# A graph network on one core: the inverse counts of the relation stage gathered from memory by GpSimd

## The chip, the cores and the metric

The kernel runs on 1 core of a Trainium2 chip. The metric is the device time of one execution in microseconds (us). The core has five engines that run their own instruction queues in order: TensorE (matrix products, written to eight PSUM banks), VectorE, ScalarE, GpSimd and SyncE (SP). SP and GpSimd also issue the DMAs of the stage looked at here. Engines wait for one another on semaphores.

## The reference, cut to what matters

Four graph layers run one after another on 1250 nodes of 1024 features and 20000 edges (`src`, `dst`, and a type 0 to 7). Each normalizes x, applies relu, and adds its output to x. The change touches the third, a relational layer with a gate:

```
out = x @ root + bias
for r in range(8):
    mask   = (edge_type == r)
    sums   = segment_sum(x[src] * mask[:, None], dst, 1250)
    cnt    = segment_sum(mask, dst, 1250)
    mean   = sums / maximum(cnt, 1.0)[:, None]
    out    = out + mean @ weight[r]
u = out
z = concatenate([u, x]) @ w_gate + b_gate
h = tanh(u) * z + x * (1 - z)
```

The kernel uses that mean @ weight is a sum over edges: with y[n, r] = x[n] @ weight[r] for each node and type, node d receives y[src, type] / max(cnt[d, type], 1) for each of its edges. The factor 1 / max(cnt, 1) of an edge is its inverse count. The whole is in float32; products are made from a high and a low part of each operand (three products: high-high, high-low, low-high).

## The kernel before

`relations_phase` holds this stage. Nodes are padded to 10 blocks (NT) of 128. Edges were sorted into quads by an earlier stage: a quad is 4 groups (QT) of 128 edges whose targets lie in one block. There are 49 quads (NQ), so 196 groups (LT). For each listed edge, `meta` holds the row of y that it reads, its target's place in the block (0 to 127, 256 for padding) and its type (8 for padding). `bq` holds each quad's block.

**Slots.** The stage is one loop of 200 slots (SLOTS), written out for every engine: s = 10 w + b. Weight w is one half (512 columns) of one of the matrices, b the node block. In a slot TensorE makes one product of 24 matmuls of 512 columns (L1858 to L1860): 8 pieces of 128 features by three part products. Slots 0 to 159 make y: w = 0 to 7 the first halves of the eight types, 8 to 15 the second halves. ScalarE copies the product out (L1585) and SP writes it to the table y0 or y1 in memory (L1538), through three buffers.

**Weights.** Pieces come by SP's DMAs into four staging buffers (L1511), ScalarE makes the high part (L1579), VectorE the low part (L1653). High and low parts have one buffer each. So the eight pieces of the next matrix are split in the last slot of a matrix (b = 9): piece k once TensorE has used old piece k, and pieces 4 to 7 are loaded only once pieces 0 to 3 are split. These splits stand in ScalarE's and VectorE's queues behind everything else that the loop gives those engines in that slot.

**Counts.** In slots 10 to 26 VectorE makes one-hots of each quad's targets and types (L1657, L1659), TensorE multiplies them (L1800), and VectorE adds the result into `cnt` [128, 10 blocks, 8 types] (L1673). In slot 29 `inverses` takes the maximum with 1 and the reciprocal, and splits it into three bf16 parts, `inv3`, whose sum is the float32 value.

**Each edge's inverse count.** This is the part around the change. From slot 30 (W0) on, one quad per slot, slots 30 to 78:
- VectorE, `pick`: one-hots again, and the block's three-part table copied into `inv_q` (L1689).
- TensorE, `turn_one_hots`, after the slot's product: the four 128x128 one-hots times the identity (L1808). ScalarE, `turned`: cast into `ohT` (L1591). It is in ScalarE's queue behind the copy of the previous y and ahead of the weight splits.
- TensorE, `weights`, a slot later: four products of `ohT` with `inv_q`, 24 columns each (L1817). VectorE, `weights`, again a slot later in its own queue: multiply with the type one-hots (L1694) and sum (L1696) into `weigh` [128, 196].

**Aggregation.** GpSimd waits until all of y0 is in memory (slot 79's write) and gathers 128 rows of 2 KB per group (L1561) into 8 buffers, that is two quads; from the third quad on it waits for the quad two back to be used. The sums of the first half run in slots 83 to 158, those of the second half in slots 163 to 198. For each group ScalarE multiplies by `weigh` for the high part (L1601), VectorE makes the low part (L1710), and TensorE adds them up by target with one-hots (L1827, L1828); VectorE adds a quad's sum to x (L1720).

SP's queue in a slot holds, in this order: the next matrix's loads (b = 2: pieces 0 to 3; b = 9: pieces 4 to 7), then the write of that slot's y.

Of the kernel before, what the change touches and what calls it, by code (L numbers as in the profile page):

```python
# [4 lines left out]
F32 = mybir.dt.float32  # L5
# [7 lines left out]
P = 128  # L13
# [8 lines left out]
R = 8  # L22
# [1421 lines left out]
def relations_phase(nc, a, t, cst, X, ps, st, keep):  # L1444
# [3 lines left out]
    with Phase(nc) as ctx:  # L1448
        def sb(name, shape, dt=F32):
            return ctx.enter_context(nc.sbuf_tensor("r_" + name, shape, dt))  # L1450
# [1 line left out]
        def sem(name):  # L1452
            return ctx.sem("r_" + name)

        ident, ident16, along, bq = cst["ident"], cst["ident16"], cst["along"], keep["bq"]
        st.begin(ctx, "r2")

        WN = 2 * R + 4
# [15 lines left out]
        def quads_at(spot):  # L1474
# [7 lines left out]
        got = sb("got", [P, GB, HALF], F32R)  # L1482
        g_hi = sb("g_hi", [P, QT, HALF], F32R)
        one_hot = sb("one_hot", [P, 2, QE], F32R)
        oh, oht, ohT = sb("oh", [P, 2, QE], F16), sb("oht", [P, 2, QT * R], F16), sb("ohT", [P, QE], BF16)
        meta, dl = sb("meta", [P, LT, REC], I32), sb("dl", [P, LT])
        weigh = sb("weigh", [P, LT])
        cnt, rest = sb("cnt", [P, NT, R]), sb("rest", [P, NT, R])
        inv3, inv_q = sb("inv3", [P, NT, 3 * R], BF16), sb("inv_q", [P, 2, 3 * R], BF16)
        picked = sb("picked", [P, QT, 3, R])  # L1490
        bias = sb("bias", [P, HALF])

        s_h, s_turned, s_hi, s_lo, s_h2out = sem("h_ready"), sem("h_turned"), sem("hT_hi"), sem("hT_lo"), sem("h2_out")
# [2 lines left out]
        s_meta, s_split, s_bias, s_u0 = sem("list_in"), sem("list_split"), sem("gate_bias_in"), sem("bias_in")  # L1496
        s_chain = sem("v_chain")
        s_oh, s_cmm, s_cadd = sem("one_hots"), sem("counted"), sem("counts_added")
        s_oh2, s_ohps, s_ohT, s_invq, s_wmm, s_weigh = (sem(n) for n in (
            "one_hots_again", "one_hots_turned", "turned_out", "inverse_picked", "weights_done", "weights_read"))  # L1500
        s_got, s_onehot, s_ghi, s_glo, s_agg, s_u = [sem(f"got{i}") for i in range(GB)], sem("agg_one_hots"), sem("got_hi"), sem("got_lo"), sem("sums_done"), sem("u_added")
        block = ctx.enter_context(nc.Block())

# [1 line left out]
        def _(sp):  # L1505
# [13 lines left out]
            for s in range(SLOTS):  # L1519
                w, b = divmod(s, NT)  # L1520
                if w == 0:
                    sp.wait_ge(s_h, b + 1)
                    sp.dma_start(t["h2"][b * P:(b + 1) * P, :], X[:, b, :]).then_inc(s_h2out, 16)
                if w == 1:
                    if b == 0:
                        sp.wait_ge(s_h2out, 16 * NT)
                        sp.wait_ge(s_turned, 2 * NT)
                    sp.dma_start(X[:, b, :], row_broadcast(a["L2_gnn_bias"], D)).then_inc(s_u0, 16)
                if w + 1 < WN and b == 2:
                    for k in range(WS):  # L1530
                        w_load((w + 1) * KD + k)
                if w + 1 < WN and b == NT - 1:
                    for k in range(WS, KD):
                        w_load((w + 1) * KD + k)
                if s < RS:
                    sp.wait_ge(s_yev, s + 1)
                    table = t[f"y{w // R}"].rearrange("(n r) c -> n r c", r=R)
                    sp.dma_start(table[b * P:(b + 1) * P, w % R, :], y[:, s % YB, :]).then_inc(s_yout[s % YB], 16)  # L1538
                elif w >= 2 * R + 2:
                    if w == WN - 1 and b == 0:  # L1540
                        sp.wait_ge(s_dev, 3 * NT)
                        sp.dma_start(bias[:, :], row_broadcast(a["L2_gnn_b_gate"][HALF:D], HALF)).then_inc(s_bias, 16)
                    sp.wait_ge(s_dev, s - RS + 1)
                    n = s - 2 * NT
                    sp.dma_start(t["zx"][b * P:(b + 1) * P, (w % 2) * HALF:(w % 2 + 1) * HALF], y[:, n % YB, :]).then_inc(s_yout[n % YB], 16)
# [3 lines left out]
        @block.gpsimd  # L1549
        def _(pool):  # L1550
            pool.wait_ge(s_meta, 16)
            for f in range(2):
                for u in range(YB):
                    pool.wait_ge(s_yout[u], 16 * len(range(u, (f + 1) * R * NT, YB)))
# [10 lines left out]
        def _(act):  # L1565
# [18 lines left out]
                    act.wait_ge(s_yout[s % YB], 16 * (s // YB))  # L1584
                nc.scalar.activation(y[:, s % YB, :], ps[s % 4][:, :], ACT.Copy).then_inc(s_yev, 1)  # L1585

            def turned(i):
                act.wait_ge(s_ohps, i + 1)
                if i >= 1:
                    act.wait_ge(s_wmm, i)  # L1590
                nc.scalar.activation(ohT[:, :], ps[6][:, :], ACT.Copy).then_inc(s_ohT, 1)  # L1591

            def part(n):
                for j in range(QT):
                    slot, e = (n % 2) * QT + j, (n % NQ) * QT + j
                    act.wait_ge(s_got[slot], 16 * (n // 2 + 1))
                    if n >= 1 and j == 0:
                        act.wait_ge(s_agg, n)
                    if n < NQ and j == 0:
                        act.wait_ge(s_weigh, n + 1)  # L1600
                    nc.scalar.activation(g_hi[:, j, :], got[:, slot, :].bitcast(F32), ACT.Copy, scale=weigh[:, e:e + 1]).then_inc(s_ghi, 1)  # L1601

            st.scalar(act)
# [9 lines left out]
            for s in range(SLOTS):  # L1613
# [4 lines left out]
                    hT(b + 2)  # L1618
                if s >= 1 and s - 1 < RS:
                    y_out(s - 1)  # L1620
                if W0 <= s < W0 + NQ:
                    turned(s - W0)
                for x in range(2):
                    for n in quads_at(2 * s + x):
                        part(n)
# [5 lines left out]
        def _(dve):  # L1631
# [43 lines left out]
            def inverses():  # L1675
                dve.wait_ge(s_cadd, NQ)
                link(nc.vector.tensor_scalar_max(cnt[:, :, :], cnt[:, :, :], 1.0))
                link(nc.vector.reciprocal(rest[:, :, :], cnt[:, :, :]))
                for j in range(3):
                    link(nc.vector.tensor_copy(inv3[:, :, j * R:(j + 1) * R], rest[:, :, :]))  # L1680
                    if j < 2:
                        link(nc.vector.tensor_tensor(rest[:, :, :], rest[:, :, :], inv3[:, :, j * R:(j + 1) * R], ALU.subtract))

            def pick(i):
                blk = nc.vector.value_load(bq[0:1, i:i + 1], min_val=0, max_val=NT - 1)
                if i >= 2:
                    dve.wait_ge(s_wmm, i - 1)
                one_hots(i, i % 2).then_inc(s_oh2, 1)
                nc.vector.tensor_copy(inv_q[:, i % 2, :], inv3[:, bass.ds(blk, 1), :].rearrange("p b r -> p (b r)")).then_inc(s_invq, 1)  # L1689

            def weights(i):
                dve.wait_ge(s_oh2, i + 1)
                dve.wait_ge(s_wmm, i + 1)
                link(nc.vector.tensor_tensor(picked[:, :, :, :], ps[7][:, 0:QT * 3 * R].rearrange("p (t j r) -> p t j r", j=3, r=R),  # L1694
                                             oht[:, i % 2, :].rearrange("p (t r) -> p t r", r=R).unsqueeze(2).to_broadcast([P, QT, 3, R]), ALU.mult))
                link(nc.vector.tensor_reduce(weigh[:, i * QT:(i + 1) * QT], picked[:, :, :, :].rearrange("p t j r -> p t (j r)"), axis=AX.X, op=ALU.add))  # L1696
                nc.vector.sem_inc(s_weigh, 1)

            def agg_one_hot(n):
                i = n % NQ  # L1700
# [45 lines left out]
            dve.wait_ge(s_meta, 16)  # L1746
            nc.vector.memset(cnt[:, :, :], 0.0)
            link(nc.vector.tensor_copy(dl[:, :], meta[:, :, 1]))
            due = -1
            for s in range(SLOTS):  # L1750
                w, b = divmod(s, NT)
# [8 lines left out]
                        count(i)  # L1760
                if s == W0 - 1:
                    inverses()
                if 0 <= s - W0 - 2 < NQ:
                    weights(s - W0 - 2)
                if 0 <= s - W0 < NQ:
                    pick(s - W0)
                if s == R * NT:
                    dve.wait_ge(s_u0, 16 * NT)
                for x in range(2):
# [14 lines left out]
        def _(pe):  # L1784
# [9 lines left out]
            def count(i):  # L1794
# [4 lines left out]
                for j in range(QT):  # L1799
                    last = nc.tensor.matmul(ps[4 + u][:, 0:R], oh[:, u, j * P:(j + 1) * P], oht[:, u, j * R:(j + 1) * R], start=(j == 0), stop=(j == QT - 1))  # L1800
                last.then_inc(s_cmm, 1)

            def turn_one_hots(i):
                pe.wait_ge(s_oh2, i + 1)
                if i >= 1:
                    pe.wait_ge(s_ohT, i)
                for j in range(QT):
                    last = nc.tensor.matmul(ps[6][:, j * P:(j + 1) * P], oh[:, i % 2, j * P:(j + 1) * P], ident16[:, :], start=True, stop=True)  # L1808
                last.then_inc(s_ohps, 1)

            def weights(i):
                pe.wait_ge(s_ohT, i + 1)
                pe.wait_ge(s_invq, i + 1)
                if i >= 1:
                    pe.wait_ge(s_weigh, i)
                for j in range(QT):
                    last = nc.tensor.matmul(ps[7][:, j * 3 * R:(j + 1) * 3 * R], ohT[:, j * P:(j + 1) * P], inv_q[:, i % 2, :], start=True, stop=True)  # L1817
                last.then_inc(s_wmm, 1)

            def sums(n):  # L1820
                pe.wait_ge(s_onehot, n + 1)
# [22 lines left out]
            for s in range(SLOTS):  # L1844
# [26 lines left out]
                for i in range(3 * (s - C0), 3 * (s - C0) + 3):  # L1871
                    if 0 <= i < NQ:
                        count(i)
                if 0 <= s - W0 - 1 < NQ:
                    weights(s - W0 - 1)
                if 0 <= s - W0 < NQ:
                    turn_one_hots(s - W0)
                for n in quads_at(2 * s + 1):
                    sums(n)

# [322 lines left out]
def gnn_kernel(nc, a, out, stop=None):  # L2203
# [3 lines left out]
    t = {"xl": nc.dram_tensor("t_xl", [NP, XL], F32, kind="Internal").ap(),  # L2207
         "xr": nc.dram_tensor("t_xr", [NP, 2 * HID], F32, kind="Internal").ap(),
         "list": nc.dram_tensor("t_list", [LT * P, REC], I32, kind="Internal").ap(),
         "y0": nc.dram_tensor("t_y0", [NP * R, HALF], F32, kind="Internal").ap(),  # L2210
         "y1": nc.dram_tensor("t_y1", [NP * R, HALF], F32, kind="Internal").ap(),
         "counts": nc.dram_tensor("t_counts", [NP, NP], F32, kind="Internal").ap(),
# [61 lines left out]
```

## Time and profile before

| | us |
|---|---|
| median of 3 runs | 3086.51 |
| the 3 runs | 3076.10, 3086.51, 3086.78 |
| the profiled execution | 3077.39 |
| its span, first to last instruction | 3075.7 |

The granted TensorE clock over the span is 0.923 of full speed. The profile is of one execution: TensorE matmuls are busy 2516.6 us, VectorE 1737.8, ScalarE 1012.1, GpSimd 830.2. The relation stage lies between about 1269 and 2690 us. Names with r_ are its tiles, t_ are tables in memory, `bank` is PSUM; PEld is the load of the stationary operand, SPq SP's DMA queue. Of a row's name "out<-in" is what is written and read. The matmul's duration in a row (389 ns) includes its pipeline; two of 512 columns start 0.225 us apart.

### The profile page before, as it was taken

The numbers are of one execution on the slowest core, as the hardware profiler recorded it, in microseconds if no ns is written. First come the engines' busy times: TensorE is split into PE (matmuls) and PEld (weight loads), VectorE is DVE, ScalarE is ACT, GpSimd is POOL, SyncE is SP. The second block draws the span as 40 slices with busy tenths as digits, with TensorE's granted clock in tenths as the row PEclk, the third lists the DMA queues.
The fourth block names the chain that finished last, engine by engine and source line by source line (L and its number), as shares of the span: only waits on it lengthen the run. The fifth ranks groups of instructions, "written<-read, shape, count | busy, mean of one in ns | idle before, by whom it ended". The sixth has DMA issues, their size and how long they took to land. (4 is left out here: it accounts for less than half of the span.)

```text
span 3075.7 us, 38275 instructions
## 1 busy us (share of the span) xinstructions
PE 2516.6 (82%) x13652; PEld 1931.0 (63%) x13652; DVE 1737.8 (57%) x2766; ACT 1012.1 (33%) x1986; POOL 830.2 (27%) x790
## 2 busy tenths in 40 slices
PE   4465566624969889798999999999999998898989
PEld 2344355512446567676777787777777766676877
DVE  5767899987941199433232234444445776666331
ACT  0221255514444442411222234333333444322210
POOL 0000477710055077000000023333333555500000
PEclk9777688856989999899999999999999999999999
DMA  3000355524345422342212145545554566555023
GB/s 96 0 16 21 104 152 146 144 27 129 101 144 141 139 48 75 127 151 76 83 69 83 69 155 165 168 157 180 166 161 152 176 185 182 171 181 212 1 99 122
DMA packets 199300, 367.16 MB, mean 119 GB/s; under 512 B 36364, under 2 KB 97539, under 8 KB 198983
## 3 DMA queue, kind: packets, MB, share of 16 engines
q1 hardware_dynamic: 147248, 223.69, 21.8%
q0 software_dynamic: 47904, 137.89, 16.6%
q10 hardware_dynamic: 3958, 3.14, 0.5%
q8 instruction: 109, 1.79, 0.2%
q14 instruction: 81, 0.66, 0.1%
HBM read 266.96 MB, written 96.14 MB: 118 GB/s over the span
## 5 line engine op out<-in xcount | busy, mean ns | idle before, releaser
L1561 POOL DMA_INDIRECT r_got<-t_y,r_meta x392 | 383.1, 977 | 1064.3 <-DMA t_y<-r_y 598.3
L1858 PE MATMUL bank<-r_w_hi,r_hT_hi 128*128 128x512 f32 x1600 | 636.0, 398 | 27.4 <-DVE r_w_lo L1653 23.2
L1859 PE MATMUL bank<-r_w_lo,r_hT_hi 128*128 128x512 f32 x1600 | 625.7, 391 | 0.0
L1860 PE MATMUL bank<-r_w_hi,r_hT_lo 128*128 128x512 f32 x1600 | 625.7, 391 | 0.0
L1710 DVE SCALAR_TENSOR_TENSOR r_got<-r_got,r_weigh,r_g_hi 128x512 fp32r<-128x512 f32 x392 | 273.2, 749 | 195.6 <-ACT r_g_hi L1601 194.5
L1858 PEld LDWEIGHTS bank<-r_w_hi,r_hT_hi 128*128 128x128 f32 x1600 | 301.7, 189 | 103.6 <-DVE r_w_lo L1653 24.6
L1860 PEld LDWEIGHTS bank<-r_w_hi,r_hT_lo 128*128 128x128 f32 x1600 | 301.6, 189 | 64.4
L1859 PEld LDWEIGHTS bank<-r_w_lo,r_hT_hi 128*128 128x128 f32 x1600 | 302.1, 189 | 59.5
L708 POOL DMA_INDIRECT m_gl<-t_xl,lsrc x208 | 224.3, 1078 | 395.1 <-POOLq L66 332.0
L1601 ACT ACTIVATE r_g_hi<-r_got,r_weigh 128x512 fp32r<-128x512 f32 x392 | 257.8, 715 | 178.3 <-PE bank L1828 125.8
L1222 POOL DMA_INDIRECT t_list<-rec,cell x160 | 212.5, 1328 | 334.2 <-issue 241.1
L1585 ACT ACTIVATE r_y<-bank 128x512 f32<-128x512 f32 x160 | 95.3, 595 | 391.3 <-PE bank L1860 391.3
L1653 DVE TENSOR_TENSOR r_w_lo<-r_stage,r_w_hi 128x512 fp32r<-128x512 f32 x160 | 106.8, 691 | 166.6 <-ACT r_w_hi L1579 166.4
L1827 PE MATMUL bank<-r_g_hi,r_one_hot 128*128 128x512 f32 x392 | 165.1, 421 | 26.0 <-DVE r_got L1710 25.4
L1828 PE MATMUL bank<-r_got,r_one_hot 128*128 128x512 f32 x392 | 154.1, 393 | 0.0
L1579 ACT ACTIVATE r_w_hi<-r_stage 128x512 fp32r<-128x512 f32 x160 | 99.1, 631 | 109.5 <-DMA r_stage<-in_L_gnn_weight_dram 65.3
L1020 PE MATMUL bank<-u_one_c,u_one_r 128*128 128x320 f16 x208 | 56.7, 354 | 93.0 <-DVE u_one_c L943 56.1
L1827 PEld LDWEIGHTS bank<-r_g_hi,r_one_hot 128*128 128x128 f32 x392 | 73.7, 188 | 78.7 <-DVE r_got L1710 58.9
L613 PE MATMUL bank<-e_in_tile,e_prod 128*128 128x208 f16 x170 | 53.5, 347 | 75.6 <-DVE e_prod L495 75.6
L1720 DVE TENSOR_TENSOR x<-x,bank 128x512 f32 x98 | 67.3, 687 | 74.8 <-PE bank L1828 72.6
L1591 ACT ACTIVATE r_ohT<-bank 128x512 bf16<-128x512 f32 x49 | 29.3, 597 | 227.5 <-PE bank L1808 227.5
L1209 DVE CUSTOM_DVE_ANT_0 a_prod<-h,a_vec 128x1024 f32<-128x1024 f32 x20 | 24.6, 1229 | 138.5 <-ACT h L1199 138.2
(367 smaller groups left out, 4398.8 us busy)
## 6 DMA issues: line engine op xcount, KB each, us to landing
t_y<-r_y SPq DMA_DIRECT2D x160, 256.0 KB, 2.1
r_stage<-in_L_gnn_weight_dram SPq DMA_DIRECT2D x128, 256.0 KB
t_tiles<-u_pairs SPq DMA_DIRECT2D x52, 320.0 KB, 2.5
a_c_in<-t_tiles SPq DMA_DIRECT2D x128, 130.0 KB
m_xrq<-t_xr SPq DMA_DIRECT2D x208, 64.0 KB
t_x<-x SPq DMA_DIRECT2D x20, 512.0 KB, 6.0
t_counts<-a_c_out SPq DMA_DIRECT2D x64, 100.0 KB
q_p<-t_counts SPq DMA_DIRECT2D x10, 640.0 KB
```

What stands on the lines that cost most here:

```text
L708: pool.indirect_dma_start(out=gl[:, n % NG, i, :], out_offset=None, in_=t["xl"][:, :], in_offset=bass.IndirectOffsetOnAxis(ap=lsrc[:, 4 * ...
L1222: pool.indirect_dma_start(out=t["list"][:, :], out_offset=bass.IndirectOffsetOnAxis(ap=keep["cell"][0:EP, c:c + 1], axis=0), in_=keep["rec ...
L1561: pool.indirect_dma_start(out=got[:, slot, :].bitcast(F32), out_offset=None, in_=t[f"y{f}"][:, :], in_offset=bass.IndirectOffsetOnAxis(ap= ...
L1579: nc.scalar.activation(w_hi[:, n % KD, :], stage[:, n % WS, :], ACT.Copy).then_inc(s_whi, 1)
L1601: nc.scalar.activation(g_hi[:, j, :], got[:, slot, :].bitcast(F32), ACT.Copy, scale=weigh[:, e:e + 1]).then_inc(s_ghi, 1)
L1653: nc.vector.tensor_tensor(w_lo[:, n % KD, :], stage[:, n % WS, :], w_hi[:, n % KD, :].bitcast(F32), ALU.subtract).then_inc(s_wlo, 1)
L1710: nc.vector.scalar_tensor_tensor(out=got[:, slot, :], in0=got[:, slot, :].bitcast(F32), scalar=weigh[:, e:e + 1], in1=g_hi[:, j, :].bitcas ...
L1827: nc.tensor.matmul(ps[4 + n % 2][:, :], lhs, g_hi[:, j, :], start=(j == 0), stop=False)
L1828: last = nc.tensor.matmul(ps[4 + n % 2][:, :], lhs, got[:, (n % 2) * QT + j, :], start=False, stop=(j == QT - 1))
L1858: nc.tensor.matmul(ps[s % 4][:, :], hT_hi[:, k, rows], w_hi[:, k, :], start=(k == 0), stop=False)
L1859: nc.tensor.matmul(ps[s % 4][:, :], hT_hi[:, k, rows], w_lo[:, k, :], start=False, stop=False)
L1860: last = nc.tensor.matmul(ps[s % 4][:, :], hT_lo[:, k, rows], w_hi[:, k, :], start=False, stop=(k == KD - 1))
```

## The change

The three-part table, the turned one-hots and their products are gone. `inverses` now keeps one float32 tile `inv`. Behind slot 29's y and ahead of slot 30's, SP writes it to a new table `t_inv` in memory, 10240 values, one for each node and type. At the stage's start `name_pairs` computes for all 196 groups at once the place in that table of each edge's (target, type) pair: the quad's block times 1024 + the place in the block times 8 + the type, with padding held to the block's last entry. GpSimd, at the head of its queue, waits for the list, the pairs and the table, and then issues 196 indirect DMAs, each of 128 single values, into the columns of `weigh`. The message gathers stand behind them. ScalarE waits for all 196 ahead of the first quad instead of one by one.

The core of the diff (left out are tiles, semaphores, and the calls of the removed functions in the loops of ScalarE, VectorE and TensorE, which go with them):

```
# sync
+                if s == W0:
+                    sp.wait_ge(s_inv, 1)
+                    sp.dma_start(t["inv"].rearrange("(b p r) a -> p b (r a)", p=P, r=R), inv[:, :, :]).then_inc(s_invout, 16)
# gpsimd
             pool.wait_ge(s_meta, 16)
+            pool.wait_ge(s_pair, 1)
+            pool.wait_ge(s_invout, 16)
+            for e in range(LT):
+                pool.indirect_dma_start(out=weigh[:, e:e + 1], out_offset=None, in_=t["inv"][:, :],
+                                        in_offset=bass.IndirectOffsetOnAxis(ap=pair_at[:, e:e + 1], axis=0)).then_inc(s_weigh, 16)
# scalar
-            def turned(i):
-                act.wait_ge(s_ohps, i + 1)
-                if i >= 1:
-                    act.wait_ge(s_wmm, i)
-                nc.scalar.activation(ohT[:, :], ps[6][:, :], ACT.Copy).then_inc(s_ohT, 1)
-                    if n < NQ and j == 0:
-                        act.wait_ge(s_weigh, n + 1)
+                    if n == 0 and j == 0:
+                        act.wait_ge(s_weigh, 16 * LT)
# vector: inverses
-                link(nc.vector.reciprocal(rest[:, :, :], cnt[:, :, :]))
-                for j in range(3):
-                    link(nc.vector.tensor_copy(inv3[:, :, j * R:(j + 1) * R], rest[:, :, :]))
-                    if j < 2:
-                        link(nc.vector.tensor_tensor(rest[:, :, :], rest[:, :, :], inv3[:, :, j * R:(j + 1) * R], ALU.subtract))
-            def pick(i): ...
-            def weights(i): ...
+                nc.vector.reciprocal(inv[:, :, :], cnt[:, :, :]).then_inc(s_inv, 1)
+            def name_pairs():
+                link(nc.vector.scalar_tensor_tensor(out=pair[:, :], in0=dl[:, :], scalar=float(R), in1=meta[:, :, 2], op0=ALU.mult, op1=ALU.add))
+                link(nc.vector.tensor_scalar(pair[:, :], pair[:, :], float(P * R - 1), None, ALU.min))
+                nc.vector.scalar_tensor_tensor(out=pair_at[:, :].rearrange("p (i t) -> p i t", t=QT), in0=bq[:, :].unsqueeze(2).to_broadcast([P, NQ, QT]), scalar=float(P * R),
+                                               in1=pair[:, :].rearrange("p (i t) -> p i t", t=QT), op0=ALU.mult, op1=ALU.add).then_inc(s_pair, 1)
# vector: ahead of the loop
             link(nc.vector.tensor_copy(dl[:, :], meta[:, :, 1]))
+            name_pairs()
# tensor
-            def turn_one_hots(i): ...
-            def weights(i): ...
```

## Rows read from the trace of the kernel before

**Rows 1.** The page, part 1: busy time, share of the span, instructions.
```profile
PE 2516.6 (82%) x13652; PEld 1931.0 (63%) x13652; DVE 1737.8 (57%) x2766; ACT 1012.1 (33%) x1986; POOL 830.2 (27%) x790
```
**Rows 2.** Waits, 1471 to 1791: engine, line, waited for: us, times, longest.
```profile
ACT r_ohT L1591 <- PE bank L1808: 227.5, 49, 5.3
DVE r_picked L1694 <- PE bank L1817: 149.9, 41, 6.4
```
**Rows 3.** Stretches: length, busy of PE, PEld, DVE, ACT, POOL, clock, DMA share, GB/s.
```profile
1471.32:1790.52 319.20, 300.64 (x1593) 237.52 (x1593) 92.98 (x283) 76.86 (x139) 0.00 (x0) 0.99 0.21 75
1477.09:1524.07 46.98, 46.98 (x260) 37.74 (x258) 9.81 (x35) 8.68 (x16) 0.00 (x0) 1.00 0.20 68
1524.07:1542.61 18.54, 13.95 (x68) 10.58 (x66) 7.83 (x18) 6.77 (x12) 0.00 (x0) 0.91 0.25 86
1589.60:1607.53 17.93, 12.83 (x68) 9.38 (x66) 8.04 (x19) 6.77 (x12) 0.00 (x0) 1.00 0.26 88
1654.52:1672.32 17.80, 14.32 (x69) 10.40 (x66) 8.04 (x19) 6.75 (x12) 0.00 (x0) 0.90 0.26 90
1719.30:1737.37 18.07, 12.99 (x68) 9.27 (x66) 8.12 (x19) 6.76 (x12) 0.00 (x0) 1.00 0.26 87
...
1790.52:1796.05 5.53, 5.53 (x29) 4.58 (x26) 3.80 (x7) 2.35 (x4) 0.00 (x0) 1.00 0.38 129
1849.50:1855.41 5.91, 5.61 (x26) 4.35 (x24) 2.73 (x4) 3.13 (x5) 1.89 (x2) 1.00 0.79 231
...
1796.05:1806.93 10.88, 10.88 (x50) 9.01 (x48) 0.00 (x0) 1.20 (x2) 7.61 (x8) 1.00 0.63 193
```
**Rows 4.** Timeline, changes of weights: start, length, engine, line, operation, [idle before].
```profile
1530.64 0.60 ACT L1591 ACTIVATE r_ohT<-bank 128x512 bf16<-128x512 f32 x1 [5.25 <-PE bank L1808]
1531.13 2.18 ACT L1579 ACTIVATE r_w_hi<-r_stage 128x512 fp32r<-128x512 f32 x4
...
1532.63 0.47 PE L1858 MATMUL bank<-r_w_hi,r_hT_hi 128*128 128x512 f32 x1 [2.02 <-DVE r_w_lo L1653]
...
1785.57 2.53 ACT L1579 ACTIVATE r_w_hi<-r_stage 128x512 fp32r<-128x512 f32 x4
...
1786.96 2.23 SPq L1511 DMA_DIRECT2D r_stage<-in_L_gnn_weight_dram  x4
...
2269.45 0.50 PE L1858 MATMUL bank<-r_w_hi,r_hT_hi 128*128 128x512 f32 x1 [1.36 <-DVE r_w_lo L1653]
```
**Rows 5.** Timeline of VectorE, start of the relation stage.
```profile
1269.03 0.21 DVE L1748 CAST r_dl<-r_meta 128x196 f32<-128x196 int32 x1
1269.91 1.29 DVE L1648 TENSOR_TENSOR r_hT_lo<-bank,r_hT_hi 128x512 fp32r<-128x512 f32 x2 [0.67 <-ACT r_hT_hi L1572]
```
**Rows 6.** Timeline: the reciprocal on VectorE, and SP's queue in slot 30.
```profile
1455.08 0.65 DVE L1678 RECIPROCAL r_rest<-r_cnt 128x80 f32<-128x80 f32 x1
...
1474.71 9.90 SPq L1538 DMA_DIRECT2D t_y<-r_y  x3
```
**Rows 7.** GpSimd's indirect DMAs: durations, groups, landing, a stretch, the first message gather.
```profile
L1561 POOL DMA_INDIRECT r_got<-t_y,r_meta x392: 940/946/1462, 1796.9 to 2674.2; - x196
...
DMA to landing us min/median/max: 3.2/3.8/7.9
...
L708 POOL DMA_INDIRECT m_gl<-t_xl,lsrc x208 | 224.3, 1078 | 395.1 <-POOLq L66 332.0 <-issue 63.1
...
L1222 POOL DMA_INDIRECT t_list<-rec,cell x49: 1182/1187/2493, 1143.8 to 1226.6; - x49
...
1143.50:1228.00 84.50, 77.91 (x389) 63.58 (x389) 81.31 (x92) 24.15 (x22) 67.36 (x49) 1.00 0.28 70
...
1796.91 0.98 POOL L1561 DMA_INDIRECT r_got<-t_y,r_meta  x1 [569.08 <-DMA t_y<-r_y]
```
**Rows 8.** Timeline of ScalarE, its first work on gathered messages.
```profile
1807.62 2.56 ACT L1601 ACTIVATE r_g_hi<-r_got,r_weigh 128x512 fp32r<-128x512 f32 x4
```
**Rows 9.** Line L1653, 1791 to 2700: min/median/max ns, first and last start.
```profile
L1653 DVE TENSOR_TENSOR r_w_lo<-r_stage,r_w_hi x92: 682/692/696, 1790.5 to 2597.6; 128x512 fp32r<-128x512 f32 x92
```

More of the change, by code:

```diff
@@ L1453, in sem @@
             return ctx.sem("r_" + name)
-        ident, ident16, along, bq = cst["ident"], cst["ident16"], cst["along"], keep["bq"]
+        ident, along, bq = cst["ident"], cst["along"], keep["bq"]
         st.begin(ctx, "r2")
@@ L1484, in relations_phase @@
         one_hot = sb("one_hot", [P, 2, QE], F32R)
-        oh, oht, ohT = sb("oh", [P, 2, QE], F16), sb("oht", [P, 2, QT * R], F16), sb("ohT", [P, QE], BF16)
+        oh, oht = sb("oh", [P, 2, QE], F16), sb("oht", [P, 2, QT * R], F16)
         meta, dl = sb("meta", [P, LT, REC], I32), sb("dl", [P, LT])
         weigh = sb("weigh", [P, LT])
-        cnt, rest = sb("cnt", [P, NT, R]), sb("rest", [P, NT, R])
-        inv3, inv_q = sb("inv3", [P, NT, 3 * R], BF16), sb("inv_q", [P, 2, 3 * R], BF16)
-        picked = sb("picked", [P, QT, 3, R])
+        cnt, inv = sb("cnt", [P, NT, R]), sb("inv", [P, NT, R])
+        pair, pair_at = sb("pair", [P, LT]), sb("pair_at", [P, LT], I32)
         bias = sb("bias", [P, HALF])
@@ L1498, in relations_phase @@
         s_oh, s_cmm, s_cadd = sem("one_hots"), sem("counted"), sem("counts_added")
-        s_oh2, s_ohps, s_ohT, s_invq, s_wmm, s_weigh = (sem(n) for n in (
-            "one_hots_again", "one_hots_turned", "turned_out", "inverse_picked", "weights_done", "weights_read"))
+        s_pair, s_inv, s_invout, s_weigh = sem("pairs_named"), sem("inverses"), sem("inverses_out"), sem("weights_in")
         s_got, s_onehot, s_ghi, s_glo, s_agg, s_u = [sem(f"got{i}") for i in range(GB)], sem("agg_one_hots"), sem("got_hi"), sem("got_lo"), sem("sums_done"), sem("u_added")
@@ L1620, in _ @@
                     y_out(s - 1)
-                if W0 <= s < W0 + NQ:
-                    turned(s - W0)
                 for x in range(2):
@@ L1677, in inverses @@
                 link(nc.vector.tensor_scalar_max(cnt[:, :, :], cnt[:, :, :], 1.0))
-                link(nc.vector.reciprocal(rest[:, :, :], cnt[:, :, :]))
-                for j in range(3):
-                    link(nc.vector.tensor_copy(inv3[:, :, j * R:(j + 1) * R], rest[:, :, :]))
-                    if j < 2:
-                        link(nc.vector.tensor_tensor(rest[:, :, :], rest[:, :, :], inv3[:, :, j * R:(j + 1) * R], ALU.subtract))
[L1684 to L1697, printed above, removed]
+                nc.vector.reciprocal(inv[:, :, :], cnt[:, :, :]).then_inc(s_inv, 1)
[4 more added lines that the diff above has]
+                                               in1=pair[:, :].rearrange("p (i t) -> p i t", t=QT), op0=ALU.mult, op1=ALU.add).then_inc(s_pair, 1)
             def agg_one_hot(n):
@@ L1762, in _ @@
                     inverses()
[L1763 to L1766, printed above, removed]
                 if s == R * NT:
@@ L1801, in count @@
                 last.then_inc(s_cmm, 1)
[L1803 to L1818, printed above, removed]
             def sums(n):
@@ L1873, in _ @@
                         count(i)
[L1874 to L1877, printed above, removed]
                 for n in quads_at(2 * s + 1):
@@ L2209, in gnn_kernel @@
          "list": nc.dram_tensor("t_list", [LT * P, REC], I32, kind="Internal").ap(),
+         "inv": nc.dram_tensor("t_inv", [NP * R, 1], F32, kind="Internal").ap(),
          "y0": nc.dram_tensor("t_y0", [NP * R, HALF], F32, kind="Internal").ap(),
```

## The prediction, on record before the result was known

> **What bounds the kernel now.** I first read the page's busy rows: TensorE 82%, nothing else above 57% [rows 1]. An average does not say what holds in the stage that is edited, so next came the waits inside the relation stage. There the long waits of the other engines are for TensorE (ScalarE's cast of the turned one-hots waits 227.5 us for it, VectorE's `picked` 149.9 us) [rows 2]. They cost nothing by themselves: TensorE is the chain, and a microsecond off it is a microsecond off the span, as long as the work after it is ready earlier too.
>
> Then I cut TensorE's time into slots (one slot = one product of a node block with one half weight matrix, 24 matmuls of 512 columns; its start is the first L1858 matmul). The edited work lies in slots 30 to 79, 1471.32 to 1790.52, 319.20 us [rows 3]. Granted clock there is 0.99, the level of 2.4 GHz; the notable exceptions are the pair of slots 39 and 40 (0.91) and the pair 59 and 60 (0.90), where TensorE has just stood still [rows 3]. The reader is to see three kinds of slot. Eight ordinary slots in a row take 46.98 us, 5.87 each, against 5.44 for slots with products alone (10.88 for the two at 1796.05). The four pairs at a change of weights inside the stage take 18.54, 17.93, 17.80 and 18.07 us. The same pair without the edited work would take 5.91 (slot 89) + 5.53 (slot 80) = 11.44.
>
> Why those pairs are so slow is in the timeline [rows 4]. ScalarE's queue in slot 39 holds, in this order: copy y of slot 38, cast the turned one-hots of slot 39 (L1591), split eight weight pieces (L1579). The turning comes after slot 39's product on TensorE, so the cast starts only at 1530.64 and the splits at 1531.13, though the weights were loaded and their places free long before; TensorE starts slot 40 at 1532.63 after idling 2.02, and stalls again for the later pieces. In slot 79 there is no cast ahead, the splits start at 1785.57, inside the slot, and slot 80 has no stall.
>
> **The change, part by part.** The profiled execution took 3077.39 us, span 3075.7; all sums start there.
>
> 1. Removed from TensorE: per quad four 128x128 turnings and four 24-column products. In 40 ordinary slots (five runs of eight, of which the first is shown; the others are 46.98 to 47.00) that is 234.94 - 40 x 5.44 = 17.3 us.
> 2. Removed: the cast that holds ScalarE back. Four pairs, 72.34 us together, become 4 x 11.44 = 45.8: 26.6 us. This is the larger half, and it is a queue order, no work of TensorE's. The low-clock stretches go with the stalls. Late next in such a pair is the reload of the staging buffer (SP issues the last four pieces at 1786.96, once the first were split) [rows 4]. It left no stall at slot 80; at the bounds this is 0 to 1.4 us per pair, the latter being the stall in slot 150, at 2269.45, the longest of those after a change of weights while gathers of 256 KB ran beside [rows 4]. I take 0, keep 7 us (five pairs) for the range.
> 3. What is left of the 319.20 us, 11.92, is slots 30 and 79; they become a pair's 11.44: 0.5 us. Sum of 1 to 3: 44.4 us.
> 4. Removed from VectorE: one-hots again, `picked`, its sum, the copies. It waited for TensorE in this stage (busy 92.98 of 319.20) [rows 3], so 0. Three passes of `inverses` go too, in a gap of ten microseconds at 1455: 0.
> 5. Added on VectorE: `name_pairs`, three operations on 128x196 at the start. The nearest row is the int-to-float copy of the same shape, 0.21 us, so about 0.8 with the links. VectorE is idle 0.67 before the next low part, at 1269.91, whose banks and data TensorE needs only two slots on (1283) [rows 5]. 0; 0.8 if that cover were gone.
> 6. Added on SP: one write of 40 KB, behind y of slot 29 (issued 1474.71) [rows 6]. It waits for the reciprocal, which ended at 1455.7, so SP doesn't stand. Behind it is y of slot 30, copied by ScalarE 0.6 us after slot 30's product, near 1477.5; three y buffers give slack of two slots. A DMA's landing is 2.1 us for t_y; this one has 1280 pieces of 32 bytes; I take 3.4, so the table is in memory at 1478.5 (bounds 1477 to 1485, the upper one an allowance for small pieces).
> 7. Added on GpSimd, otherwise empty until 1796.91: 196 gathers of 128 values of 4 bytes. They must be issued before the first gather of messages, which is queued behind them. Price, from rows 7: a gather of 2 KB rows takes 0.946 us in the median, and 0.30 lies between two (63.1 us of issue over 207 of the other gather): 1.25 us each. The mean of that other one, of 1 KB rows in another stage, is 1.078 + 0.30 = 1.38. The scatter of 12-byte records is the only one with small pieces: 1.187 + 0.30 = 1.49 typical, and in its slowest stretch 49 in 84.5 us, 1.72. I take 1.25, since the rows' length hardly shows (2 KB is cheaper than 1 KB), and direction and shape (128 rows into the on-chip memory) are those of the gathers. End: 1478.5 + 196 x 1.25 = 1723.5.
>
> When is it needed? The first message gather started 6.39 us after slot 80's start (y of slot 79 has to be written). With step 1 to 3, slot 80 starts at 1746.1, so the gathers could start at 1752.5. They have themselves some slack: the first landed about 3.8 us after 1796.9, but ScalarE took it at 1807.62, behind y of slot 82 [rows 8]; the fourth gather of the quad bounds it, about 5 us. So GpSimd may end at 1757.5, or (1757.5 - 1478.5) / 196 = 1.42 us per gather. At 1.25 there is 34 us of cover and the addition costs 0. ScalarE's new wait for all 196 weights comes with that first quad, behind it are its copies of y and with them TensorE; it too is over by then.
>
> VectorE and GpSimd can disturb each other. The rows: of the weights' low parts (two inputs on chip), 92 in the stretch with gathers took 692 ns in the median and 696 at most [rows 9], and the message gathers, with VectorE's residuals beside them, stayed at 0.946 [rows 7]. The Trainium skill, SBUF — State Buffer, Who interferes with whom, says that GpSimd and VectorE share a port pair, and that an operation with two on-chip inputs and a GpSimd instruction that reads on-chip memory block one another fully. By that rule each of the 40 low parts could hold GpSimd for its 0.69 us: 28 us, end at 1751, still in time; the trace so far shows no such block for these operations. The skill's DMA: Bandwidth & Descriptors, Anatomy of one DMA, gives about 2.0 us fixed per DMA, mostly completion, not issue. Paid one after another, 196 of them would take 392 us, an estimate from that page, and end 113 us late; by that rule it is latency, and the trace agrees, since gathers that land 3.8 us after issue start every 1.25 [rows 7].
>
> 8. After slot 80 everything has the same order as before, 44.4 us earlier. Nothing outside TensorE's chain sets a fixed time there.
>
> **Sum.** 3077.4 - 44.4 = 3033.0 on the profiled execution. The three runs are 3076.1, 3086.5 and 3086.8: the profile belongs to the lower level, the median to the upper, 9 us above, and nothing in the trace says which the next runs take. On the median the sum is 3042.1. I put 3040.
>
> **Rivals.**
> A. GpSimd is late, mildly: small pieces cost as the scatter's, 1.49 each. End 1770.5, 13 us after 1757.5, TensorE stands at slot 83 for them: 31 us gained, 3055 on the median. For it: the only small-piece row. Against: that row is a scatter of 125 rows. Chance 8%.
> B. The other side: GpSimd is the bound. From 1.65 us per gather (44.4 + 279 over 196) the stall at slot 83 eats all. At 1.72 the end is 1815.6, 58 late: 14 us slower, 3100. For it: the rate of the stretch with 49 scatters in 84.5 us. Against: there VectorE was busy 81.31 of 84.50, and most single scatters still took 1.19; here VectorE is almost empty. The far end is gathers that go one after another, each once the one before has landed: at 3.2 us, the shortest landing of a message gather, they end at 2105.7, 348 late. No row of GpSimd shows such an order; 1%. Packets of 4 bytes that clog the queues belong here too. Chance of all 7%, of which 4% by over 0.5%.
> C. The boundary stalls stay, for the staging reload or another wait: only steps 1 and 3 are gained, 18 us, 3069 on the median (0.58% faster). For it: the stalls of up to 1.4 after other changes of weights. Against: slots 30 and 80, both without. Chance 5%. Partly (up to 7 us) is in the forecast's range.
> D. What is removed comes back elsewhere, no gain within 0.5% either way (the run's own level, 9 us, can hide a third of C's gain as well): 3%.
> Forecast: 77%, 3030 to 3052.
>
> The range 3026 to 3062 holds the forecast at either level, its 7 us of boundary stalls, and A; it leaves out B, C and D. A measurement can tell about 0.5%, 15 us. Faster: forecast, A and most of C: 0.88. Same: the rest of C, D, and B's part near 1.7 us: 0.07. Slower: the rest of B and a share for what I don't see, 0.05.
>
> **What would show it.** Ordinary slots 31 to 79 at 5.44 (step 1). L1579's first split in slots 39, 49, 59, 69 within about 1.5 us of the slot's start, and pairs of 11.4 (step 2). GpSimd's first small gather near 1478.5 (step 6), its start-to-start 1.25 and last start near 1723, the first message gather near 1752.5 ended by the y write, not by its own queue (step 7). The first matmul of slot 80 at 1746. Wrong would be: small gathers over 1.42 apart, an idle TensorE at slot 83 before L1827, or pairs still above 13 us.

## The result, and the profile after

| | before | changed |
|---|---|---|
| median of 4 runs, us | 3085.84 | 3035.35 |
| lowest to highest | 3076.10 to 3086.78 | 3032.58 to 3037.91 |
| profiled execution, its span | 3077.39, 3075.7 | 3037.91, 3035.5 |

The ratio is 0.9843, 95% interval 0.9821 to 0.9865: faster by 1.6%. A second comparison, beside nine runs of before (e5 below), gave 0.986 (0.9843 to 0.9876), 3036.9 against 3079.11. The forecast was 3040 with 3026 to 3062.

The stage in which the work was removed comes first: stretches of the changed kernel, columns as in [rows 3], in the same order (the whole stage of slots 30 to 79, eight ordinary slots, the four pairs at a change of weights, slot 80, slots 81 and 82).

```profile
1473.54:1748.38 274.84, 273.33 (x1200) 224.87 (x1201) 27.07 (x40) 54.46 (x90) 187.46 (x196) 1.00 0.27 87
1479.09:1522.61 43.52, 43.52 (x193) 36.05 (x192) 0.00 (x0) 4.78 (x8) 32.12 (x34) 1.00 0.23 74
1522.61:1534.06 11.45, 11.15 (x49) 8.93 (x48) 5.29 (x8) 5.96 (x10) 8.71 (x10) 1.00 0.41 139
1577.58:1589.03 11.45, 11.15 (x50) 8.93 (x48) 5.45 (x8) 6.14 (x10) 8.89 (x9) 1.00 0.42 138
1632.55:1643.99 11.44, 11.14 (x49) 8.94 (x48) 5.45 (x8) 6.15 (x10) 8.70 (x10) 1.00 0.46 138
1687.51:1698.96 11.45, 11.15 (x49) 8.93 (x48) 5.54 (x8) 6.14 (x10) 8.93 (x9) 1.00 0.43 139
1748.38:1753.93 5.55, 5.54 (x25) 4.59 (x25) 3.36 (x5) 2.38 (x4) 0.00 (x0) 1.00 0.31 110
1753.93:1764.81 10.88, 10.88 (x50) 9.01 (x48) 0.00 (x0) 1.20 (x2) 7.58 (x8) 1.00 0.71 217
```

Against [rows 3], the stage went from 319.20 to 274.84 us, 44.36 less, and TensorE now is busy in all but 1.5 us of it. Ordinary slots take 5.44, pairs 11.45 in place of 17.8 to 18.5. The pairs have a granted clock of 1.00, where two of them stood at 0.91 and 0.90. GpSimd's 196 gathers appear in its column; ScalarE's busy time fell from 76.9 to 54.5 us and VectorE's from 93.0 to 27.1.

Next, the timeline of ScalarE in slot 39 of the changed kernel (start, length), which answers to [rows 4]: the first split now comes 0.94 us after the slot's start, not 7.06 (1531.13 against a start at 1524.07), and there is no cast before it. Line numbers are those of each run's own kernel: L1591 is here the copy of y, L1585 the split. The waits of the fifth piece and later on the reload are still there, but end in time.

```profile
1522.81 0.60 ACT L1591 ACTIVATE r_y<-bank 128x512 f32<-128x512 f32 x1 [4.84 <-PE bank L1825]
1523.55 0.63 ACT L1585 ACTIVATE r_w_hi<-r_stage 128x512 fp32r<-128x512 f32 x1
1524.51 1.72 ACT L1585 ACTIVATE r_w_hi<-r_stage 128x512 fp32r<-128x512 f32 x3 [0.33 <-PE bank L1825]
1528.40 0.63 ACT L1585 ACTIVATE r_w_hi<-r_stage 128x512 fp32r<-128x512 f32 x1 [2.18 <-DMA r_stage<-in_L_gnn_weight_dram]
```

And GpSimd's new work, which answers to [rows 7]. First SP's timeline, the issue of the table's write:

```profile
1476.87 0.43 SPq L1529 DMA_DIRECT2D t_inv<-r_inv  x1
```

Then GpSimd's timeline: the first small gather, which waits for that write, the last one, and the first message gather.

```profile
1480.43 0.99 POOL L1556 DMA_INDIRECT r_weigh<-t_inv,r_pair_at  x1 [251.88 <-DMA t_inv<-r_inv]
...
1729.18 0.94 POOL L1556 DMA_INDIRECT r_weigh<-t_inv,r_pair_at  x1 [0.30 <-issue]
...
1754.36 0.95 POOL L1567 DMA_INDIRECT r_got<-t_y,r_meta  x1 [24.23 <-DMA t_y<-r_y]
```

And the line's durations in ns (min/median/max), with its first and last start:

```profile
L1556 POOL DMA_INDIRECT r_weigh<-t_inv,r_pair_at x196: 940/945/1277, 1480.4 to 1729.2; - x196
```

GpSimd stood idle 24.23 us between its last small gather and the first message gather, and what ended that wait is y's write. So the gathers cost the span nothing.

### The profile page after: what moved, and what is told of

It is laid out like the page before. It is cut to its first block and busy times, and to the rows that moved or that the text cites. A ratio compares the mean times of both kernels' runs of the same rounds, so it can differ in the third digit from the quotient of the medians.

```text
span 3035.5 us, 36951 instructions
## 1 busy us (share of the span) xinstructions
PE 2500.3 (82%) x13260; PEld 1928.4 (64%) x13260; DVE 1672.3 (55%) x2519; ACT 991.2 (33%) x1937; POOL 1020.0 (34%) x986
## 5 line engine op out<-in xcount | busy, mean ns | idle before, releaser
L1556 POOL DMA_INDIRECT r_weigh<-t_inv,r_pair_at x196 | 187.5, 956 | 314.1 <-DMA t_inv<-r_inv 251.9
L1591 ACT ACTIVATE r_y<-bank 128x512 f32<-128x512 f32 x160 | 95.4, 597 | 600.1 <-PE bank L1825 600.1
L1585 ACT ACTIVATE r_w_hi<-r_stage 128x512 fp32r<-128x512 f32 x160 | 100.8, 632 | 109.7 <-DMA r_stage<-in_L_gnn_weight_dram 65.1
```

The source lines that it names most:

```text
L1556: pool.indirect_dma_start(out=weigh[:, e:e + 1], out_offset=None, in_=t["inv"][:, :], in_offset=bass.IndirectOffsetOnAxis(ap=pair_at[:, e: ...
```

## The experiments

e1, e2 and e6 ask why TensorE stands idle. Theory Q: because of the order of another engine's queue. Theory W: because of the work in those slots. Times below are medians in us; e1 to e4 ran on one chip beside the kernel before (3078.59), e5 and e6 on another (3079.11).

**e1: the kernel before, weight splits ahead of the cast.**

```
# scalar, in each slot
-                if W0 <= s < W0 + NQ:
+                if W0 <= s < W0 + NQ and b < NT - 1:
                     turned(s - W0)
                 ...
                     for k in range(KD):
                         w_part((w + 1) * KD + k)
+                if W0 <= s < W0 + NQ and b == NT - 1:
+                    turned(s - W0)
```

> The kernel before, with one thing moved: in the last slot of each weight matrix (slots 39, 49, 59, 69) ScalarE splits the next weights before it casts the turned one-hots. All work of the kernel before stays. Theory Q (queue order): the four slow pairs of slots, 72.3 us together, lose the wait for the slot's product and fall to about 4 x (11.44 + 0.43 x 2) = 49 us, so 23 us less: 3063 on the median of before, 3054 on its profiled run. Ordinary slots stay at 5.87. Rival W (work): the pairs are slow because of the turnings, picks and sums in them; moving the cast does nothing, 3085, or only shifts the stall to slot 40's end, where the cast now comes later (within 5 us of 3085).

Measured 3056.94, ratio 0.9925 (0.9908 to 0.9941), 21.7 us under before. ScalarE's first split in slot 39, then the stretches, first that pair, then the stage:

```profile
1527.85 2.53 ACT L1579 ACTIVATE r_w_hi<-r_stage 128x512 fp32r<-128x512 f32 x4
...
1526.65:1538.92 12.27, 11.96 (x68) 9.52 (x66) 7.85 (x18) 6.91 (x12) 0.00 (x0) 1.00 0.37 130
...
1473.91:1769.88 295.97, 294.41 (x1593) 235.92 (x1593) 92.97 (x284) 77.32 (x139) 0.00 (x0) 1.00 0.23 81
```

The instructions are those of the kernel before (1593 matmul records, as in [rows 3]), and the stage is 23.2 us shorter than its 319.20. The first split comes 1.20 us after the slot's start, all four pairs are at 12.3, and ordinary slots stay at 5.87. W falls: about half of what the whole change gives is had by moving four casts, with no gather at all.

**e2: the changed kernel, with the wait alone put back.**

```
                 if s >= 1 and s - 1 < RS:
                     y_out(s - 1)
+                if W0 <= s < W0 + NQ:
+                    act.wait_ge(s_prod, s + 1)
```

> The changed kernel, with a wait put back and no work: in slots 30 to 78 ScalarE waits for the end of the slot's product where the cast of the one-hots stood. Theory Q: pairs 39/40, 49/50, 59/60, 69/70 go from 11.45 back to about 17.5 (no instruction of the old work in them), the rest of the stage stays at 5.44: 24 to 27 us more than the changed kernel, 3060. Theory W: pairs stay under 13 us, 3035 to 3041.

Measured 3054.26, ratio 0.9914 (0.9898 to 0.9931), 17.4 us over the changed kernel's 3036.9 (e5, on another chip). ScalarE's first split in slot 39, then the first pair, the fourth, and the stage:

```profile
1529.56 2.19 ACT L1585 ACTIVATE r_w_hi<-r_stage 128x512 fp32r<-128x512 f32 x4 [4.88 <-PEq L1835]
...
1523.83:1538.84 15.01, 11.72 (x50) 8.64 (x48) 5.31 (x8) 5.80 (x10) 11.73 (x11) 1.00 0.29 94
1701.09:1719.43 18.34, 13.28 (x49) 9.97 (x48) 5.20 (x8) 5.80 (x10) 14.00 (x15) 0.91 0.22 74
1474.75:1768.86 294.11, 279.10 (x1200) 226.31 (x1201) 26.39 (x41) 53.34 (x90) 188.43 (x196) 0.99 0.25 81
```

A bare wait, with no instruction, costs 19.3 us in the stage. Q stands, but my number was too large: the pairs are 15.0, 14.8, 16.7 and 18.3, not about 17.5 each. The wait ends with the product and not with the turning and the cast, so the splits start 5.73 us after the slot's start in all four, where the kernel before had 7.06 in slot 39. The first two pairs have a clock of 1.00. The third and fourth have 0.91: their last matmuls take 0.63 us each, and in the fourth ScalarE also waits longer for the reloaded fifth piece (3.16 us, 1.95 in the first). Why these two differ from the first two was not tried. So wait and work are not quite additive: with the work there, taking the cast's wait away gives 23.2 (e1); without the work, a wait costs 19.3.

**e3 and e4: more small gathers, to find the end of the cover.** The cover is the time for which GpSimd's train of gathers can run without TensorE waiting for it. Only the count differs (24, 49); left out is the spare tile.

```
+            for e in range(49):
+                pool.indirect_dma_start(out=spare[:, e:e + 1], out_offset=None, in_=t["inv"][:, :],
+                                        in_offset=bass.IndirectOffsetOnAxis(ap=pair_at[:, e:e + 1], axis=0)).then_inc(s_weigh, 16)
             for e in range(LT):
...
-                        act.wait_ge(s_weigh, 16 * LT)
+                        act.wait_ge(s_weigh, 16 * (LT + 49))
```

> The changed kernel with 24 more of the small gathers, into a spare tile, ahead of the 196. Cover theory: GpSimd ends at 1480.4 + 220 x 1.249 = 1755.2 instead of 1730.1, about when y is in memory (1754.4), and under the bound of 1759 (1754.4 + 5) that the slack of the first quad gives: no change, 3035 within 3 us, TensorE's slots 80 to 83 as they are. Rival L (the message gathers are already late for TensorE, or small gathers clog the DMA queues): the time grows by up to 25 us.

> The changed kernel with 49 more of the small gathers, into a spare tile, ahead of the 196. Cover theory: GpSimd ends at 1480.4 + 245 x 1.249 = 1786.4, 32 us after the message gathers could start; with 5 us of slack TensorE stands 27 us in slot 83 (24 to 32), nothing is caught up later: 3062 on the median. Rival A (absorbed): two quads of buffers and TensorE's own products take up the lateness over slots 83 to 158, under 8 us. From the two runs together: a slope of 1.25 us per gather beyond a bound near 200 + 20 gathers.

Measured: e3 3040.8 (only two runs, 3035.82 and 3045.77), ratio 0.9877 (0.9856 to 0.9897), about 4 us over the changed kernel's 3036.9 of another chip; e4 3077.16, ratio 0.9998 (0.9987 to 1.0008). That is 40 over: 49 surplus gathers undo the change. For e3 I expected 3035 within 3 us and slots 80 to 83 as they were: missed, and so were both numbers for e4. The cover theory holds, with other terms. The TensorE rows of slot 83, first e3, then e4 (start, length, [idle before]):

```profile
1773.24 0.47 PE L1796 MATMUL bank<-r_g_hi,r_one_hot 128*128 128x512 f32 x1 [2.51 <-DVE r_got L1699]
...
1776.06 0.50 PE L1796 MATMUL bank<-r_g_hi,r_one_hot 128*128 128x512 f32 x1 [0.48 <-DVE r_got L1699]
```

```profile
1801.83 0.77 PE L1796 MATMUL bank<-r_g_hi,r_one_hot 128*128 128x512 f32 x1 [33.74 <-DVE r_got L1699]
1802.40 0.63 PE L1797 MATMUL bank<-r_got,r_one_hot 128*128 128x512 f32 x1
...
1806.81 0.63 PE L1827 MATMUL bank<-r_w_hi,r_hT_hi 128*128 128x512 f32 x1
...
1810.57 0.40 PE L1827 MATMUL bank<-r_w_hi,r_hT_hi 128*128 128x512 f32 x1
```

In e4 the message gathers began at 1796.81, 42 us later than y allows (6.0 after slot 80's start, 1748.79). TensorE lost 38.5 us in slot 83 (46.05 against 7.54) and no slot after it gave any back. Idle time is 34.3 of that. The other 4.2 are matmuls of 0.63 us in place of 0.39, until 1810.2: after standing still for 33.74 us TensorE was granted the level of 1.2 GHz (clock 0.50 in the last stretch below, 0.59 over slot 83):

```profile
1748.79:1765.21 16.42, 16.42 (x73) 13.59 (x73) 3.14 (x5) 3.43 (x6) 12.64 (x13) 1.00 0.37 112
1765.21:1811.26 46.05, 11.77 (x33) 7.94 (x32) 4.29 (x6) 3.48 (x5) 31.96 (x35) 0.59 0.24 68
1801.83:1810.40 8.57, 8.03 (x17) 5.16 (x18) 3.54 (x5) 1.96 (x3) 6.74 (x7) 0.50 0.68 201
```

I had left out this low clock, and had the pace wrong: e4's train of 245 was to end at 1786.4 and ended at 1796.8. e3's 220 gathers ran from 1482.72 to 1763.40, 1.28 us apart, not 1.249 (see the last section), so its first message gather was 8 us late (1764.65), and TensorE stood 3.0 us for it. Slot 83 grew by 4.0 in all. Another 1.0 went in slot 80, where TensorE waited for a weight's low part; e4, whose train ran through that slot too, lost nothing there.

The slack is the lateness that costs TensorE nothing. From e3 it is 5 us, as forecast; from e4 it is 42 - 34.3, near 8. In e4 ScalarE took the first message 3.4 us after its issue, in e3 6.9, while a reload of weights ran beside it; whether the reload is the cause was not tried. The rival that lateness is absorbed falls: from e3 to e4 the message gathers come 33.8 us later and slot 83 is 34.5 us longer, one for one.

**e5: the changed kernel again.** No edit.

> The changed kernel, beside the kernel before on one chip, many times. Stage theory: the change is worth the 44.4 us of slots 30 to 79 and nothing else, so the medians lie 42 to 47 us apart, ratio 0.985 to 0.9865. Rival: the 50 us between the first two medians are real, and there is a gain outside the stage too: 49 us or more, ratio under 0.9842.

Measured 3036.9 against 3079.11: 42.2 apart, ratio 0.986 (0.9843 to 0.9876). In its trace the stage takes 274.99. The rival, a gain outside the stage too, falls. The first comparison's 50 us held about 6 to 8 that belong to the level of the runs of before (3086 there, 3079 in the two later comparisons), not to the change.

**e6: one step further, TensorE's counting products inside the slot.**

```
# tensor, inside the product's loop over pieces k
+                    if b and k in (1, 3, 5) and s >= C0 and 0 <= 3 * (s - C0) + k // 2 < NQ:
+                        count(3 * (s - C0) + k // 2)
...
-                for i in range(3 * (s - C0), 3 * (s - C0) + 3):
+                for i in range(3 * (s - C0), 3 * (s - C0) + 3) if not b else ():
                     if 0 <= i < NQ:
                         count(i)
```

> The changed kernel, with TensorE's counting products (slots 10 to 26, three quads a slot) moved from behind the slot's product to its pieces 1, 3 and 5, except in the two slots at a change of weights. The same instructions, another order. Theory Q again (a queue's order, not work, leaves TensorE idle): 14 slots lose the 0.97 us that TensorE stands for VectorE's one-hots, 13.6 us, and slot 20, now 11.5 because the weight splits stand behind counts that wait for slot 19's end, falls to about 7.5, 4 us: 17 to 18 us under the changed kernel, 3017, faster than both. Rival V (VectorE bounds three quads a slot at 2.3 us of one-hots and adds): it isn't bound by work at 6 us a slot; but if its waits for each product chain up, TensorE stands inside the slot instead and the gain is under 5 us.

Measured 3018.7, ratio to before 0.9802 (0.9784 to 0.9821), 18.2 us under e5. The stretch of slots 10 to 29, first e5, then e6:

```profile
1337.17:1476.92 139.75, 119.98 (x676) 94.50 (x677) 54.46 (x166) 22.02 (x37) 0.00 (x0) 1.00 0.33 106
```

```profile
1333.16:1455.85 122.69, 120.11 (x676) 91.28 (x677) 54.19 (x166) 22.23 (x37) 0.00 (x0) 1.00 0.38 121
```

The two slots that follow a change of weights in this stretch, 10 and 20, keep their counting products behind the product. Same 676 matmul records, 17.1 us less, and what went is TensorE's idle time (19.8 to 2.6), so the rival V, that TensorE would stand inside the slot instead, falls. Ordinary slots fell from 6.98 to 6.12, slot 20 from 10.8 to 6.97. This is the fastest version.

## Why the prediction was right, step by step

- **Steps 1 to 3** (turnings and products 17.3, pairs 26.6, ends 0.5): the stage lost 44.36 us where the sum had 44.4. Ordinary slots are 5.44, pairs 11.45 (forecast 11.44), in both traces of the changed kernel. The split of the sum by cause needs a caveat: e1 shows that the order of the cast alone is worth 23.2; the 26.6 for the pairs include 3.4 us of work in them. No stall by the staging reload came in these two traces, which I had left at 0 to 7; the only one of this kind is e3's 1.0 in slot 80. The low clock in two of the pairs went with the stalls, as said.
- **Step 4, VectorE's work:** 92.98 to 27.07 us in the stage, with no gain of its own to be seen: TensorE was the chain.
- **Step 5, `name_pairs`:** 1268.17 to 1269.3 in the trace, 1.1 us with the links, not 0.8. The next low part began at once. Slots 0 to 9 took 63.0 us and 62.8 in the two traces, before 62.7: at most 0.3.
- **Step 6:** the table had landed 2.7 us after the issue, where I took 3.4, and the first gather started 0.9 us after that. It started at 1480.43 rather than 1478.5, since slot 30 itself began 2.2 us later in this run.
- **Step 7, the gathers:** right on the median of one (0.945), wrong on the sum. I multiplied a median and had 245 us; it was 249.7 (1480.4 to 1730.1). Cover was 24.2 us plus the slack of 5, so 29, not 34. It made no difference here and would have with 24 more. The 28 us by which VectorE's low parts could have held GpSimd did not come: the eleven gathers that took over 1.0 us all run beside such a low part, but they lost 2.3 us together, and the low parts took 692 ns in the median and 730 at most. Reloads of weights run in the same stretches, so even those 2.3 are not shown to be VectorE's.
- **Step 8:** nothing outside the stage answers to an edit. In the profiled pair, slots 10 to 29 took 3.0 us more and 84 to 159 took 3.5 more than before; in e5's trace 0.1 and 0.6. That is a difference between executions: e1, whose edit does not reach slots 10 to 29, took 1.6 more there than before.
- **Levels:** I placed 3040 between a sum on the profiled execution (3033.0) and one on the median (3042.1). Measured were 3035.35 and 3036.9. What the record bears out is the difference of 44.4 in the stage; 3040 itself was a choice between two levels, and that it came out within 5 us owes something to luck. Why runs of before lay near 3086 once and near 3079 later stays open.
- **Rivals:** A and B have their place, at slot 83, shown by e3 and e4; their condition (1.42 and 1.65 us per gather) was not met at 1.28. C did not come, and neither did D: nothing that was removed came back elsewhere.

## What to carry to other kernels

Before pricing removed work by its busy time, look at where it stands in the queues: a cast of 0.6 us that waits for the end of a product, ahead of work that could start earlier, cost 23 us in four places, and moving it would have given half the gain with no other edit. Where a transfer is to be hidden under a stage, price the whole train by first start and last start of a like one, pauses included, not by a median, and state how many more would fit; here 196 fitted, 220 cost a few microseconds, 245 cost the whole gain.

## What the runs showed of the hardware that I had not expected

An indirect gather of 128 single 4-byte values occupies GpSimd as long as one of 128 rows of 2 KB: 945 against 946 ns in the median. And the train has a pause: once in the 196, after 1621.68, the next one started 4.07 us later with nothing shown as the reason. First the changed kernel, then e4:

```profile
1621.68 0.94 POOL L1556 DMA_INDIRECT r_weigh<-t_inv,r_pair_at  x1 [0.30 <-issue]
1625.75 0.94 POOL L1556 DMA_INDIRECT r_weigh<-t_inv,r_pair_at  x1 [3.13 <-issue]
...
1773.08 0.95 POOL L1560 DMA_INDIRECT r_weigh<-t_inv,r_pair_at  x1 [4.03 <-issue]
```

With eleven others that took 1.03 to 1.28 us, this is the difference between 1.25 and 1.276 per gather. The pause has a fixed place: in all six traces with a train it stands ahead of the 114th gather, whether the train begins with surplus gathers or not, and whether that falls at 1609 or at 1631 us. e4's train of 245 has a second one, ahead of the 227th, another 113 on. So it goes with the count of gathers issued, or with the place in the program, and not with what happens to run beside it. The scatter of the kernel before has such pauses too (3.38 and 3.19 us at 928.6 and 1143.8). What causes them was not tried.
